# A fused attention and mixture-of-experts kernel: a second output buffer, outputs clipped and scaled one unit later, and an earlier weight split in half tiles

### Which function is being tuned?

```python
x = x + xattn(layernorm(x), ctx)            # 16 heads, softmax over 77 keys, output projection
xf = layernorm(layernorm(x)) * ln_g + ln_b  # 4096 tokens
gate, idx = softmax(top_k(xf @ router_w, 2))      # 8 experts, 2 for each token
for e in range(8):
    h  = layernorm(xf) * eg[e] + eb[e]
    x1 = h @ W1[e] + b1[e]                        # 256 -> 1024
    x2 = clip(h @ W2[e] + b2[e], -20, 20)
    hid = clip(x1 * x2 * sigmoid(x2), -1e4, 1e4)
    out += gate[e] * clip(hid @ Wo[e] + bo[e], -1e4, 1e4)   # 1024 -> 256
return x + out
```

### What does the change do?

Three things. The output buffer `yo` is doubled; tile j uses `yo[j % 2]`, and its bias addition waits for the scatter of tile j-2 and not of j-1. Clip and scaling of a tile's outputs leave u3 of the next tile: they come at the end of the unit behind it, which is u4 of the next tile where that is F, and u0 of the tile after the next where the next is H. In the last tile's end they come behind the first `late`. And in an H tile that has an F behind it, the four weight pieces of the F are split two in u0, one in u1, one in u2, where they were one, one, two.

```diff
-            "HF": {0: [(1, 1, 0)], 1: [(1, 1, 1)], 2: [(1, 0, 0), (1, 0, 1)]},
+            "HF": {0: [(1, 1, 0), (1, 1, 1)], 1: [(1, 0, 0)], 2: [(1, 0, 1)]},
...
+def outputs_after(j, u):
+
+    if u == LAG and j:
+        return j - 1
+    return j - 2 if u == 0 and j >= 2 and UNITS[j - 1] == LAG else None
...
-        yo = sb("yo", [P, 4, D])
+        yo = [sb(f"yo{i}", [P, 4, D]) for i in range(2)]
...
-                        in_=yo[:, s, :], in_offset=None, bounds_check=ROWS - 1,
+                        in_=yo[j % 2][:, s, :], in_offset=None, bounds_check=ROWS - 1,
...
-                    if u == LAG - 1 and j:
-                        scale_out(j - 1)
+                    if outputs_after(j, u) is not None:
+                        scale_out(outputs_after(j, u))
...
             def ending(tiles):
                 for n in range(UNIT0[tiles], UNIT0[tiles] + LAG):
                     late(n, UNIT0[tiles])
+                    if n == UNIT0[tiles] and UNITS[tiles - 1] == LAG:
+                        scale_out(tiles - 2)
                 scale_out(tiles - 1)
...
             def finish_tile(j):
                 n = SUBS[j]
                 e.wait_ge(down_mm, UNIT0[j + 1])
-                if j:
-                    e.wait_ge(f_scatter, 16 * SUB0[j])
+                if j >= 2:
+                    e.wait_ge(f_scatter, 16 * SUB0[j - 1])
...
+            def clip_out(j):
+                y_j = yo[j % 2][:, 0:SUBS[j], :]
                 e.wait_ge(y_added, YBANK0[j + 1])
-                e.tensor_scalar(yo[:, 0:n, :], yo[:, 0:n, :], CLIP_OUT, -CLIP_OUT, ALU.min,
-                                ALU.max).then_inc(y_clipped, 1)
+                e.tensor_scalar(y_j, y_j, CLIP_OUT, -CLIP_OUT, ALU.min, ALU.max).then_inc(
+                    y_clipped, 1)
...
                     if u == LAG - 1 and j:
                         finish_tile(j - 1)
+                    if outputs_after(j, u) is not None:
+                        clip_out(outputs_after(j, u))
...
+                    if n == UNIT0[tiles] and UNITS[tiles - 1] == LAG:
+                        clip_out(tiles - 2)
                 finish_tile(tiles - 1)
+                clip_out(tiles - 1)
```

More of the change, by code:

```diff
@@ L970, in scale_out @@
                 for s in range(SUBS[j]):
-                    e.activation(yo[:, s, :], yo[:, s, :], ACTF.Copy,
+                    e.activation(yo[j % 2][:, s, :], yo[j % 2][:, s, :], ACTF.Copy,
                                  scale=gate[j % 4][:, s:s + 1]).then_inc(y_scaled, 1)
@@ L1447, in finish_tile @@
                 e.wait_ge(down_mm, UNIT0[j + 1])
-                if j:
-                    e.wait_ge(f_scatter, 16 * SUB0[j])
+                if j >= 2:
+                    e.wait_ge(f_scatter, 16 * SUB0[j - 1])
                 for s in range(n // 2):
                     e.tensor_tensor(
-                        yo[:, 2 * s:2 * s + 2, :],
+                        yo[j % 2][:, 2 * s:2 * s + 2, :],
                         down_bank[s][:, :].rearrange("p (s d) -> p s d", d=D),
```

### What did one profiled run look like?

How to read it: one execution, slowest core, us unless ns; L and a number is a source line. 1 busy time by engine, 2 the same in 40 slices (tenths; PEclk the granted TensorE clock), 3 DMA queues, 4 the chain that set the end, 5 groups by cost and what they waited for, 6 DMA issues and landing times.

```text
span 998.6 us, 19448 instructions
## 1 busy us (share of the span) xinstructions
PE 931.0 (93%) x6368; PEld 827.8 (83%) x6368; DVE 790.8 (79%) x1770; ACT 681.9 (68%) x1347; POOL 421.2 (42%) x647
## 2 busy tenths in 40 slices
PE   4999999999988898999999999999999999999883
PEld 2788878878877687889898898989898989889883
DVE  1668888888886898788787878878887878787882
ACT  2567767776765776667776767777676777676761
POOL 3455577776774747123231406060414232241412
PEclk9899999999998999999999999999999999999997
DMA  6232333423353376346554555555556545455522
GB/s 148 40 65 46 68 83 71 102 66 71 78 155 111 128 258 189 108 133 172 155 158 154 121 183 143 168 118 187 133 157 159 167 133 166 143 131 180 156 57 23
DMA packets 131825, 126.95 MB, mean 127 GB/s; under 512 B 59824, under 2 KB 117120, under 8 KB 131584
## 3 DMA queue, kind: packets, MB, share of 16 engines
q1 hardware_dynamic: 118272, 107.60, 36.3%
q0 software_dynamic: 13440, 17.97, 10.1%
HBM read 99.26 MB, written 25.88 MB: 125 GB/s over the span
## 4 chain that ended last, share of the span: by engine, by line
PE 55%; DVE 16%; issue 9%; POOL 8%; ACT 8%; DMA 2%; SPq 1%; POOLq 0%; ACTq 0%; DVEq 0%
PE bank L1730 27%; PE bank L1760 14%; PE bank L1602 4%; DVE wl L1402 3%; PE bank L1579 2%; PE bank L1542 2%; PE bank L1524 2%; POOL z_rows L680 2%; ACT wh L912 2%; ACT yo L971 2%; DVE yo L1451 2%; POOL v_blocks L668 1%; DVE xl L1408 1%; PE bank L1709 1%; POOL root L639 1%
## 5 line engine op out<-in xcount | busy, mean ns | idle before, releaser
L733 POOL DMA_INDIRECT out_rows<-yo,token x72 | 127.6, 1772 | 422.7 <-ACT yo L971 408.1
L1730 PE MATMUL bank<-xh,wh 128*128 128x512 f32 (+1 forms) x768 | 264.2, 344 | 21.9 <-DVE hid L1433 16.1
L1730 PE MATMUL bank<-xl,wh 128*128 128x512 f32 (+1 forms) x768 | 259.3, 338 | 0.0
L1730 PE MATMUL bank<-xh,wl 128*128 128x512 f32 (+1 forms) x768 | 258.3, 336 | 0.0
L1402 DVE TENSOR_TENSOR wl<-raw,wh 128x1024 fp32r<-128x1024 f32 x144 | 173.5, 1219 | 27.3 <-ACT wh L912 27.1
L1730 PEld LDWEIGHTS bank<-xh,wh 128*128 128x128 f32 x768 | 146.0, 190 | 40.9 <-DVE hid L1433 19.9
L1760 PE MATMUL bank<-wh,hh 128*128 128x256 f32 x576 | 163.5, 284 | 1.8 <-DVE yo L1451 1.1
L1760 PE MATMUL bank<-wh,hl 128*128 128x256 f32 x576 | 163.0, 283 | 0.0
L1760 PE MATMUL bank<-wl,hh 128*128 128x256 f32 x576 | 163.0, 283 | 0.0
L1730 PEld LDWEIGHTS bank<-xh,wl 128*128 128x128 f32 x768 | 145.8, 190 | 15.9
L1730 PEld LDWEIGHTS bank<-xl,wh 128*128 128x128 f32 x768 | 146.2, 190 | 10.9
(11 more groups left out here) (166 smaller groups left out, 1838.7 us busy)
## 6 DMA issues: line engine op xcount, KB each, us to landing
raw<-in_W SPq DMA_DIRECT2D x48, 1024.0 KB, 5.0
raw<-in_Wo SPq DMA_DIRECT2D x24, 1024.0 KB, 6.4
shared<-z_rows SPq DMA_DIRECT2D x10, 520.0 KB, 5.1
xs<-in_x SPq DMA_DIRECT2D x32, 128.0 KB, 3.0
out_rows<-x SPq DMA_DIRECT2D x32, 128.0 KB, 2.3
bo_row<-in_bo SPq DMA_DIRECT2D x24, 128.0 KB, 4.1
zg<-z_rows SPq DMA_DIRECT2D x10, 260.0 KB, 3.7
k_blocks<-k_parts SPq DMA_DIRECT2D x128, 19.2 KB
```

The lines of the kernel that those rows point to most:

```text
L733: e.indirect_dma_start(out=out, out_offset=bass.IndirectOffsetOnAxis(ap=token[j % 4][:, s:s + 1], axis=0), in_=yo[:, s, :], in_offset=None ...
L1730: mm = e.matmul(ps[:, h * cols:(h + 1) * cols], ws[j % 2][:, w, c, m * P:(m + 1) * P], xx[j % 2][:, c, 0:cols], start=(h == 0 and c == 0 a ...
```

### What were the times without the change?

| | |
|---|---|
| median of 3 runs | 1006.01 us (1001.2 to 1011.37) |
| profiled execution, its time | 1000.73 us |
| profiled execution, span | 998.6 us |
| TensorE busy | 931.0 us (93%) |
| VectorE busy | 790.8 us (79%) |
| ScalarE busy | 681.9 us (68%) |
| GpSimd busy | 421.2 us (42%) |
| granted TensorE clock, mean | 0.981 |
| last bias addition of the trace | starts at 986.03 us |

### Did it help?

The kernel now needs 1.6% less time.

The changed kernel takes 987.01 us (median of 10 runs, 984.35 to 992.44); the kernel before, run beside it, 1002.51 us. The ratio is 0.9841 with a 95% interval of 0.9812 to 0.9871: 15.5 us faster, between 13 and 19. The forecast was 16.8 us off, and 988 us. Its profiled execution has a span of 985.9 us against 998.6, so the two traces show 12.7 us. The difference between 12.7 and 15.5 is of the size by which single executions differ.

A forecast was written before the change was run, and what follows sets the result against it. TensorE, 93% busy, bounds the kernel; gains come only from its idle time, 1.76 us per F H pair. 14.1 + 3.5 - 0.8 = 16.8 us, mostly taken from the 1006.01 us median: 988 us, range 981 to 995 (8 in 10: 979 to 998).

The forecast's parts named there:

- The pairs, 14.1 us: Eight F H pairs: each loses its whole 1.76 us TensorE stall, 14.1 us in all; low bound 11.4.
- the loop that it named: H's u3: ScalarE's high hidden and Silu stand behind its scaling, VectorE's gate times value needs both; 1.76 us lost per pair.
- Both margins, 2.6 and 1.8 us: Gate times value ready before TensorE wants it: 2.6 us for H's u3, 1.8 us for F's u0.
- the stall did not move to u2 of F: Rival A, chance 0.12: the stall moves to u2 of F, 0.8 us of each pair's 1.76 come back; 996 us.
- The later place does it alone, with 1.5 us to spare: H's u3: moving clip and scaling out removes the stall, margin 1.5 us; the new split raises it to 2.6.
- Two pieces in u0 of H, at nothing: H's u0: the added weight piece puts 1.14 us on VectorE, costed at nothing, with 2.7 us of cover.
- Scatters and the second buffer in the pairs, nothing: Mid-kernel: second buffer gives nothing; scatters start 2 to 3 us later, perhaps run longer, without changing the sum.
- F1 and F2, -0.8 us: F behind F: clip and scaling in u4 delay the next tile's rows; loss 0.8 us, between 0 and 1.5.
- The tail, 3.5 us: Last H tiles: earlier loads and a vanished wait bring the end 3.5 us earlier, bounds 0 and 6.
- The work that waits for the loads: Tail: H21's low piece done sooner, so Wo and W2 loads and TensorE's work behind them come 1.9 us earlier.
- The step at H23's start: ScalarE's 2.71 us at its branch end before the high hidden is due, so TensorE's 2.09 us wait goes.
- the very end: Last tile: the addition no longer waits for a scatter, the last scatter still does; second buffer gives nothing of its own.

The follow-up runs named there:

- defer_only: Changed kernel with the old split of weight pieces in H tiles (one, one, two), keeping second buffer and later clip and scaling: 986.01 us, ratio 0.9861.
- split_only: Kernel before with only the new split of weight pieces in H tiles (two, one, one): 994.02 us, ratio 0.9927.
- one_buffer: Changed kernel with one output buffer again, bias addition waiting for the scatter of the tile before: 986.44 us, ratio 0.9866.
- scale_only: Changed kernel with the clip back right behind the bias additions, only the scaling one unit later: 979.6 us, ratio 0.9802.
- scale_loads2: scale_only with W2 and W1 of the next tile loaded ahead of this tile's Wo only where three H tiles follow each other: 977.5 us, ratio 0.9769.

### Why was the prediction right, and where it was not?

**The pairs, 14.1 us: right.** 13.9 us, from the loop that it named. That the units' own spacing and not the 1.42 us of idle time was the right price (8 x 1.42 = 11.4) shows here too. Both margins, 2.6 and 1.8 us, came out within 0.1 us, so the stall did not move to u2 of F.

**The later place does it alone, with 1.5 us to spare; the new split only widens the margin: right.** defer_only shows the first; split_only would have given 1.1 us of the 1.75.

**Two pieces in u0 of H, at nothing: right.** No TensorE wait is in H tiles before H22.

**Scatters and the second buffer in the pairs, nothing: right.** one_buffer is as long between the cuts. Nor did a scatter become longer: its 72 instructions on GpSimd took 123.2 us, 127.6 before.

**F1 and F2, -0.8 us: right in mechanism, a little small.** 1.06 us. But it was told as a price of the later scaling, and it was the later clip's: scale_only has none of it, and the early wait of 1.3 us in F1 goes for good there. The 3.1 us that I put between addition and clip are what the clip costs in its new place; that it could stay in the old one while only the scaling moves, the prediction did not ask.

**The tail, 3.5 us: wrong in size, 0.9 us.** Three terms. The work that waits for the loads came 1.6 us earlier, not 1.9. The step at H23's start, 1.6 us in the sum, gave 0.5. There I followed ScalarE's jump, which is now over early, and TensorE's wait behind it, which went; VectorE's jump I did not reckon with. It had lain under a wait of 4.32 us for ScalarE. Its row now:

```profile
949.67 0.69 DVE L1451 TENSOR_TENSOR hl<-hid,hh 128x512 fp32r<-128x512 f32 x1 [3.16 <-issue]
```

That ran beside TensorE's own work in H23's u0 here, since TensorE ran slowly just then. The windows of the changed kernel and of defer_only for the same products (last three figures PEclk, DMA, GB/s):

```profile
944.50:948.20 3.70, 3.70 (x19) 3.70 (x20) 1.97 (x5) 1.99 (x4) 0.00 (x0) 0.54 0.84 286
```

```profile
942.50:946.20 3.70, 3.70 (x31) 3.70 (x32) 2.23 (x6) 1.88 (x4) 0.00 (x0) 1.00 0.88 286
```

The granted clock was 0.54 in the one, nearly all of it at the level of 1.2 GHz, and 1.00 in the other, at 2.4 GHz. From the first of the 24 gate and value products to the first output product it took 4.43 us and not 2.94. So the wait of 2.09 us is gone here partly by luck: at full clock, in defer_only, TensorE is there sooner and VectorE's jump holds it.

```profile
949.24 0.39 PE L1747 MATMUL bank<-xh,wh 128*128 128x256 f32 x1 [0.79 <-DVE hid L1442]
```

In one_buffer it waits 1.06 us there, in scale_only 1.26. Set against defer_only, with that wait, the lower clock cost 0.4 us up to the output product of u1. Ahead of it TensorE had waited 2.12 and 1.78 us in the changed kernel, 1.82 and 1.50 in defer_only. The second trace of the changed kernel has the low clock (0.54) at the same place, behind a wait of 2.02 us. But the length of the wait alone does not decide: behind 2.63 us in the kernel before, and 2.12 us in this trace, the granted clock was 1.00. What does is open.

The third term is the very end, which I costed at nothing and which lost 1.18 us: 20.45 to 21.63. I had named the low hidden and gate times value in front of the clip and the last scatter that waits for the one before, and took it as even with what the second buffer gives. That much was right: the scatter of H22 starts 1.7 us later behind its bias addition, and the last scatter 1.8 us sooner behind the landing. What I did not have is the landing between them, 5.34 us where it had been 4.13. With an early clip the end is 18.60 us with two buffers and 20.24 with one, so there the buffer is worth 1.6 us; with the late clip it is 21.1 to 21.6 and 21.84.

**The time, 988 us: met, in part by luck.** Behind the first cut the two traces add up to 13.9 - 1.1 + 0.9 = 13.7 us, 3.1 less than the 16.8 forecast, 2.6 of it in the tail. The median moved more, 15.5 us. And the forecast started from 1006.01 us, a median of three; that of ten runs is 1002.51, from which the same gain would have given 985.7 us.

The version that beats both kernels and keeps the choice of tiles is scale_loads2, at 0.9769 of the kernel before: the scaling one unit later, the clip where it was, two buffers, the new split, and the turned loads in the last H tiles. How the early clip does without the new split, no run shows.

### What carries over to other kernels?

When an engine of a tightly coupled pair stops for the other in the middle of a unit, look at what stands behind the stop in its own program: moving the stop behind that work took away all eight stalls, while taking one of two weight pieces out of the work in front of it took two thirds of each. Move only the instruction that stops: the clip, moved along with the scaling, cost 2.9 us of TensorE waits in F1 and F2 and 3 us at the end, of which 1.3 are the longer landing. And cost the last tile by itself: what is hidden in a steady loop (a late clip, a jump, a scatter's landing) is on the path there.

### What did the runs show of the hardware?

A jump to code that the engine has not run yet took 2.7 to 3.6 us on VectorE and 2.71 on ScalarE, and lay hidden as long as the engine had something longer to wait for. TensorE's clock fell to the lower level for some 3.7 us in the tail of both traces of the changed kernel, after waits of about 2 us, and did not in another kernel's trace after waits of 1.8 and 1.5 us, nor in the kernel before after one of 2.63 us; the products under it took 1.5 us longer, of which 0.4 us reached the path. The second scatter of H22, 128 rows, landed in 3.7 to 4.1 us in eleven traces, and in 4.9 to 5.3 us in the three with the late clip and two buffers. The stretch up to the first cut, nearly all of it work that is the same in all kernels, varied from 378.06 to 384.65 us, more than most of the effects measured here; its cause is open.
